# Output biases of the feed-forward blocks written into PSUM by ScalarE instead of a TensorE product

**Trace summary.** How to read it: one execution, slowest core, us unless ns; L and a number is a source line. 1 busy time by engine, 2 the same in 40 slices (tenths; PEclk the granted TensorE clock), 3 DMA queues, 4 the chain that set the end, 5 groups by cost and what they waited for, 6 DMA issues and landing times.

```text
span 920.1 us, 29025 instructions
## 1 busy us (share of the span) xinstructions
PE 812.6 (88%) x9547; PEld 721.7 (78%) x9578; DVE 686.2 (75%) x2142; ACT 545.9 (59%) x1256; POOL 540.4 (59%) x543
## 2 busy tenths in 40 slices
PE   2468899999739999999999999997999999999993
PEld 2345689998738898989867778897898899999772
DVE  6875987787346798888688889887977646666675
ACT  3545566866506777777744566764857666666541
POOL 3577706555774177651548774764060767777775
PEclk9968999999968999999999999998999999999997
DMA  7945434556523555543453344552353676799842
GB/s 219 289 115 130 127 75 122 142 158 155 142 61 107 110 134 127 132 112 98 113 110 83 92 116 102 117 130 81 88 117 106 151 159 154 155 186 198 165 109 83
DMA packets 232793, 118.89 MB, mean 129 GB/s; under 512 B 141583, under 2 KB 223310, under 8 KB 232654
## 3 DMA queue, kind: packets, MB, share of 16 engines
q1 hardware_dynamic: 216270, 83.44, 38.1%
q0 software_dynamic: 16384, 33.59, 15.0%
HBM read 25.99 MB, written 59.51 MB: 93 GB/s over the span
## 4 chain that ended last, share of the span: by engine, by line
PE 64%; DVE 12%; POOL 8%; ACT 8%; issue 7%; DMA 1%; ACTq 0%; POOLq 0%; DVEq 0%
PE yps L677 9%; PE yps L678 9%; PE yps L679 9%; PE hps L655 8%; PE hps L654 8%; PE hps L656 8%; POOL yg L539 4%; ACT xn L759 4%; POOL slots_in L525 4%; PE c L589 3%; PE c L622 3%; DVE gl L1108 3%; ACT g L795 2%; PE yps L669 2%; PE c L582 2%
## 5 line engine op out<-in xcount | busy, mean ns | idle before, releaser
L795 ACT ACTIVATE g<-hps,b1t 128x256 f32<-128x256 f32 (+1 forms) x832 | 349.9, 519 | 105.6 <-PE hps L656 104.2
L525 POOL DMA_INDIRECT slots_in<-xhl,idx x256 | 265.4, 1037 | 242.9 <-DVE idx L969 136.1
L1108 DVE TENSOR_TENSOR gl<-g 128x512 bf16<-128x512 f32 x480 | 316.2, 691 | 110.8 <-ACT g L795 104.5
L677 PE MATMUL yps<-w2h,g 128*128 (+1 forms) x1920 | 339.7, 223 | 25.0 <-DVE gl L1108 24.9
L539 POOL DMA_INDIRECT yg<-slots_out,gix x256 | 266.3, 1040 | 127.5 <-issue 76.5
L679 PE MATMUL yps<-w2h,gl 128*128 (+1 forms) x1920 | 339.2, 223 | 0.0
L678 PE MATMUL yps<-w2l,g 128*128 (+1 forms) x1920 | 339.1, 223 | 0.0
L655 PE MATMUL hps<-xT,w1h 128*128 128x256 bf16 (+1 forms) x832 | 243.6, 293 | 2.1 <-issue 0.5
L656 PE MATMUL hps<-xT,w1l 128*128 128x256 bf16 (+1 forms) x832 | 243.2, 292 | 0.0
L654 PE MATMUL hps<-xT,w1h 128*128 128x256 bf16 (+1 forms) x801 | 231.9, 289 | 2.6 <-issue 2.2
L677 PEld LDWEIGHTS yps<-w2h,g 128*128 128x128 bf16 x1920 | 191.7, 100 | 30.9 <-issue 23.8
(11 more groups left out here) (140 smaller groups left out, 677.0 us busy)
## 6 DMA issues: line engine op xcount, KB each, us to landing
slots_out<-yout SPq DMA_DIRECT2D x88, 256.0 KB
slots_in<-xhl SPq DMA_DIRECT2D x16, 512.0 KB, 3.5
slots_in<-zero SPq DMA_DIRECT2D x54, 128.0 KB
X<-in_L_attn_x_dram SPq DMA_DIRECT2D x8, 512.0 KB, 6.8
wst<-in_L_ffn_w_dram SPq DMA_DIRECT2D x16, 256.0 KB, 4.6
slots_in<-xhl,idx POOLq DMA_INDIRECT x256
yg<-slots_out,gix POOLq DMA_INDIRECT x256
out_dram<-X SPq DMA_DIRECT2D x32, 128.0 KB
```

Source lines behind the costliest of these rows:

```text
L525: pool.indirect_dma_start(xbuf[:, :], bass.IndirectOffsetOnAxis(idx[:, f % 2, a:a + 1], 0), xhl[:, f % 2, a % TILES, :], None).then_inc(sc ...
L677: pe.matmul(bank[:, t, :], gh, at_expert(w2h, e, cols), start=False, stop=False)
L795: last = act.activation(g32[:, n % 2, j, own], hps[j][:, own], ACT.Gelu, bias=b1t[:, bass.ds(e * HC + j, 1)])
L1108: dve.tensor_tensor(gl[:, g, j, :], g32[:, g, j, :], top_half(g32[:, g, j, :]), ALU.subtract).then_inc(lo_done, 1)
```

**Starting point.**

- time, median of 3: 917.31 us
- time of the profiled execution: 921.79 us
- its span: 920.1 us
- PE busy: 812.6 us (88%)
- DVE busy: 686.2 us (75%)
- ACT busy: 545.9 us (59%)
- POOL busy: 540.4 us (59%)
- granted TensorE clock, mean: 0.954
- chain that ended last, share of the span: PE 64%, DVE 12%, POOL 8%, ACT 8%, issue 7%

**Reference program.**

```python
x = x + 0.5 * ffn(layernorm(x))
x = x + attention(layernorm(x))
x = x + 0.5 * ffn(layernorm(x))

def ffn(xf):                       # 8 experts, 2 per token, hidden size 512
    combine = ...                  # softmax weights of the two best experts of each token
    for e in range(E):
        h = gelu(xf @ w1[e] + b1[e])
        out = out + combine[:, e:e+1] * (h @ w2[e] + b2[e])
    shared = gelu(xf @ ws1 + bs1) @ ws2 + bs2
    return out + shared
```

**Modification.** The biases are also loaded once as `b2all`, repeated on all 128 partitions. From block 2 on ACT writes the expert's bias into the bank `yps` of the block, right behind the block's Gelus, and PE's products add to what stands there. ACT waits for the bank to be free, where PE waited before, and PE waits for ACT's write (`bias_put`). Blocks 0 and 1 keep a bias product.

```diff
+        b2all = sb("b2all", [P, NX, P])
...
+            sp.dma_start(b2all[:, 0:experts, :], b2.rearrange("(a e) d -> a e d", a=1).to_broadcast([P, experts, P])).then_inc(b2_spread, 16)
+            sp.dma_start(b2all[:, experts, :], bs2.rearrange("(a d) -> a d", a=1).to_broadcast([P, P])).then_inc(b2_spread, 16)
...
-                if n >= 2 and routed(n - 2):
-                    pe.wait_ge(y_ready, routed_until(n - 1))
-                elif n >= 2:
-                    pe.wait_ge(y_added, shared_until(n - 1))
-                for h, e in enumerate(es):
-                    own = slice(h * tiles, (h + 1) * tiles)
-                    pe.matmul(bank[:, own, :].rearrange("p t d -> p (t d)"), at_expert(sel, e, slice(0, P)),
-                              b2rep[:, own, :].rearrange("p t d -> p (t d)"), start=h == 0, stop=False)
+                if n < 2:
+                    pe.matmul(bank[:, :, :].rearrange("p t d -> p (t d)"), at_expert(sel, SH, slice(0, P)),
+                              b2rep[:, :, :].rearrange("p t d -> p (t d)"), start=True, stop=False)
+                else:
+                    pe.wait_ge(bias_put, n - 1)
...
+            def put_bias(n, es):
+
+                if n == 2:
+                    act.wait_ge(b2_spread, 32)
+                if routed(n - 2):
+                    act.wait_ge(y_ready, routed_until(n - 1))
+                else:
+                    act.wait_ge(y_added, shared_until(n - 1))
+                tiles = BT // len(es)
+                for h, e in enumerate(es):
+                    last = act.activation(yps[n % 2][:, h * tiles:(h + 1) * tiles, :],
+                                          b2all[:, bass.ds(e, 1), :].to_broadcast([P, tiles, P]), ACT.Copy)
+                last.then_inc(bias_put, 1)
...
-                    gelus(n + 2)
+                    es = gelus(n + 2)
+                    if n + 2 >= 2:
+                        put_bias(n + 2, es)
                 parts(2 * n)
```

More of the change, by code:

```diff
@@ L242, in macaron_block @@
         b2_zeroed, b2_loaded, b2_order, b2_ready = sem("b2_zeroed"), sem("b2_loaded"), sem("b2_order"), sem("b2_ready")
+        b2_spread, bias_put = sem("b2_spread"), sem("bias_put")
         y_stored = [sem(f"y_stored{i}") for i in range(RING)]
@@ L676, in down @@
                         gh = top_half(g32[:, g, j, t * P:(t + 1) * P])
-                        pe.matmul(bank[:, t, :], gh, at_expert(w2h, e, cols), start=False, stop=False)
-                        pe.matmul(bank[:, t, :], gh, at_expert(w2l, e, cols), start=False, stop=False)
+                        pe.matmul(bank[:, t, :], gh, at_expert(w2h, e, cols), start=False, stop=False, skip_group_check=n >= 2)
+                        pe.matmul(bank[:, t, :], gh, at_expert(w2l, e, cols), start=False, stop=False, skip_group_check=n >= 2)
                         last = pe.matmul(bank[:, t, :], gl[:, g, j, t * P:(t + 1) * P], at_expert(w2h, e, cols), start=False,
-                                         stop=j == HC - 1 and t == BT - 1)
+                                         stop=j == HC - 1 and t == BT - 1, skip_group_check=n >= 2)
                 last.then_inc(down_done, 1)
@@ L797, in gelus @@
                     last.then_inc(gelu_done, 1)
+                return es
+            def put_bias(n, es):
[10 more added lines that the diff above has]
+                last.then_inc(bias_put, 1)
             def take_y(n):
```

**Predicted.** The prediction took the kernel as bound by PE where the change acts, and summed 917.3 - 18 (saving) + 3 (new waits) + 1 (load) = 903 us, 8 times in 10 between 892 and 914.

**Outcome.** Run time went up by 2.2%.

The changed kernel takes 937.62 us (median of 4 runs, 935.56 to 938.53) against 917.35 us before in the same session: ratio 1.0215, 95% interval 1.0191 to 1.0238. The profiled execution of before took 921.79 us and that of after 935.56 us, so a comparison of the two traces shows 13.7 us of spans, less than the 20.3 us of the medians.

A forecast was written before the change was run, and what follows sets the result against it.

The forecast's parts named there:

- TensorE loses 0.22 us of work per block: Two bias products ahead of a block's other products take PE 0.22 us; dropped from 118 of 120 blocks, 26 us.
- ScalarE gets some 88 us of copies: Bias copies behind each block's Gelus: 0.8 us per routed block, 0.6 per shared, about 88 us; ACT 59% to about 70%.
- the 84 that were added up: Between 300 and 400 us, with some 16 blocks, ACT would come to about 84 of 100 us.
- The copies come nearly a whole step before `down` needs them: Copies behind Gelus mostly fill ACT's 162.6 us idle ahead of the copy out; 3 us of new waits for Gelu.
- A shared block's copy was taken to be like a routed one's: Behind a shared block's Gelus, one copy of 128x512 was estimated at 0.6 us.
- 70% of the saving reaches the end, 18 us: Of PE's 26 us over the run, 70% gets through, 18 us; elsewhere PE waits longer or scatters and gathers come late.
- The load of the spread biases delays the start by up to 2 us: Loading `b2all`, 0.6 MB, may push the kernel's start back by up to 2 us; the sum counts 1 us.
- The rival named for a slower time: ACT paces the busy middle, late Gelus delaying DVE and `down` 0.3 us per block: 36 us lost, 927 us; slower 0.13.

**Why the prediction was wrong.**

The main cause of the slower time is the place of the bias copies in ScalarE's in-order queue. They stand ahead of the normalise (the layer norm of a chunk of rows) for which TensorE waits, and the longer wait is followed by a halved TensorE clock. With the copies only moved behind the normalise, the kernel took 915.6 us against 937.6; with the copies where the change put them and the old products kept as well, it still took 941.6, against 918.5 for the kernel before beside both.

- *TensorE loses 0.22 us of work per block (512 token rows), 26 us in all.* The price held: most steps from block to block are 0.22 us shorter, and the 48 products of `down`, the block's second product, run as fast into a bank written by ScalarE as before (2.62 us from first to last start in both, the median block).
- *ScalarE gets some 88 us of copies.* This held: 83 us, 0.44 us for 128x256 and 0.60 for 128x512. Between 300 and 400 us ScalarE came to 78 of 100 us, not to the 84 that were added up: 13 blocks fall there and not 16, and the copies' records overlap those ahead of them.
- *The copies come nearly a whole step before `down` needs them, so most of it falls into the idle time ahead of the copy out; 3 us of new waits.* This is the step that failed. It asked when the copies are needed and what ScalarE waits for later, and not what stands right behind them in its queue. In eight steps that is a normalise for which TensorE idles already. These eight steps alone became 19.2 us longer. A wait of 1.4 us grew to 2.2, and behind seven of the eight the granted clock was 0.50, that is 1.2 GHz in place of 2.4, for 3.3 us or more.
- *No term for the clock.* The prediction took the clock of the busy stretches as given. The time at half clock rose from 84 to 126 us. The Trainium skill, "TensorE: Matmul & The Clock Gate", section "Terms", prices time at a gated clock as that time times the missing share of the clock; by it the added 42 us at half clock are an estimate of 21 us, or of 17 without the 8 us that lie behind TensorE's last product, where a low clock delays nothing. The rows agree in size: of the eight steps with a longer wait for the normalise, the one at which the clock stayed up, with the same wait of 2.24 us, lost 0.62 us, and those with a fall of 3.4 us lost 2.0 to 2.3, so a fall cost some 1.5 us. When TensorE was kept at work through these waits by products that nothing reads, the clock fell at none of the eight and the kernel took 924.9 us.
- *A shared block's copy was taken to be like a routed one's.* It isn't: it waits for VectorE's addition to free the bank. Before, TensorE had that wait, and none of its idle time was put down to it; now ScalarE holds it at the head of its queue, 3.5 us in the step that lost most, 5.57 us in all.
- *70% of the saving reaches the end, 18 us.* Mis-sized. With neither the bias products nor ScalarE's copies (the output biases left out) the kernel took 911.8 us, 6.7 us less than before: a quarter of 26. Everything saved behind block 87 of 120 is lost (some 7 us), for the last 128 gathers fill GpSimd's queue without a gap (170.7 of 171.3 us) and start when block 87 is stored. Ahead of that, part of the saving goes into waits: with neither products nor copies, TensorE's waits for the normalised rows grew from 30.2 to 34.1 us and those for VectorE's low halves from 24.9 to 29.7.
- *The load of the spread biases delays the start by up to 2 us.* It cost nothing that shows: the first `down` began 0.1 us earlier than before (64.5 us after the start against 64.6).
- *The rival named for a slower time*, late Gelus that hold up VectorE's low halves, isn't what happened: TensorE's waits for these went from 24.9 to 30.9 us, and to 29.7 without any copies. The waits for the normalised rows, which it didn't name, went from 30.2 to 40.5 us and carried the loss, with the low clock behind them.

The prices add up nearly: copies with the products kept +23.1 us (941.59 less 918.49), missing products without copies -6.7, together +16.4, measured +20.3. The 4 us between aren't split further; they go with the low clock, 126 us with both changes against 95 with the copies alone and 87 with the missing products alone. The loss in the first nine blocks (5.7 us by block 8 in the changed kernel, 1.9 with the copies moved behind the normalise) is read from the traces only and not tested by itself.

**What to carry to other kernels.**

Work moved to an engine with idle time isn't free by its share of busy time: look at the instruction that will stand right behind it in that engine's queue, and at who waits for that one. A wait that moves with the work, here for a free bank, also moves to the head of another queue. And where the matrix engine idles a little at one place in every round, a slightly longer idle can cost more by the clock than by its own length; check the granted clock behind it before and after, and whether the saved time lies ahead of what sets the end.

**What the runs showed of the hardware.**

Not expected: how small a lengthening of an idle wait went with falls of the clock. In the kernel before, TensorE's eight idle waits for the normalised rows of 1.31 to 1.49 us left the granted clock at 1.00. In the changed kernel TensorE had been busy at full clock up to each of these waits too; they lasted 2.23 us and more, and at seven of the eight the clock went to 0.50, for 3.4 us, or for 6.8 us at the longest wait, during which the fall began. It isn't the length alone: a wait of 2.24 us had no fall behind it in the same run, and with neither bias products nor copies one of 2.05 us had one while one of 2.15 had none. With these waits filled by products that nothing reads, all but 0.53 to 0.98 us of them, the clock fell at none of the eight.
